# Setting the causal mask of an attention on GpSimd, after the exponential, in place of a mask matmul

**Profile.** One profiled execution on the slowest core, in us unless ns is written; L12 is line 12 of the kernel. 1 busy time (PEld: TensorE's weight loads), 2 busy tenths in 40 slices (PEclk: granted clock), 3 DMA queues, 4 the chain that ended last, 5 costly groups with the idle time before them and its releaser, 6 DMA issues. The chain is left out here.

```text
span 2748.9 us, 67671 instructions
## 1 busy us (share of the span) xinstructions
PE 2500.2 (91%) x26848; PEld 1787.8 (65%) x26848; DVE 1949.9 (71%) x3760; ACT 1279.7 (47%) x1945; POOL 78.4 (3%) x94
## 2 busy tenths in 40 slices
PE   5999888888898984999999999999959999999999
PEld 4777777777777773333333333333249999999998
DVE  6877777777777773987888888888355565656554
ACT  3333333333333320466666666666734445454444
POOL 0000000000000002100000000000060000000000
PEclk9999999999999997999999999999979999999999
DMA  2011000011100001210111101100030101010100
GB/s 73 14 25 25 21 21 21 22 24 26 26 21 21 22 19 53 70 40 24 59 30 38 55 21 50 39 24 13 12 120 23 34 23 36 21 38 19 38 19 27
DMA packets 138282, 90.14 MB, mean 33 GB/s; under 512 B 68544, under 2 KB 130624, under 8 KB 138048
## 3 DMA queue, kind: packets, MB, share of 16 engines
q1 hardware_dynamic: 136448, 81.34, 10.4%
q0 software_dynamic: 1600, 5.24, 0.6%
HBM read 56.89 MB, written 29.36 MB: 31 GB/s over the span
## 5 line engine op out<-in xcount | busy, mean ns | idle before, releaser
L1268 DVE TENSOR_REDUCE a_mx<-a_pm 128x1 f32<-128x512 f32 (+3 forms) x1120 | 709.4, 672 | 146.1 <-PE a_pm L1166 83.9
L1250 ACT ACTIVATE a_pt<-a_sc 128x1024 f32<-128x1024 f32 (+3 forms) x640 | 544.8, 897 | 361.8 <-PE a_sc L1190 189.6
L1166 PE MATMUL a_pm<-a_ka,a_qa 96*128 96x512 bf16 (+3 forms) x1280 | 402.9, 355 | 15.6 <-DMA a_qa<-q_scratch 11.7
L1187 PE MATMUL a_sc<-a_qa,a_ka 98*128 98x512 bf16 (+3 forms) x1280 | 354.5, 349 | 29.8 <-ACT a_pt L1250 18.5
L1166 PEld LDWEIGHTS a_pm<-a_ka,a_qa 96*128 96x128 bf16 x1280 | 123.8, 98 | 306.8 <-DVE a_mx L1268 213.5
L1206 PE MATMUL a_po<-a_pt,a_v_st 128*32 128x512 f32 (+3 forms) x2560 | 300.9, 542 | 0.1
L1793 DVE TENSOR_TENSOR e_h_lo<-v_all,e_h_hi 128x512 fp32r<-128x512 f32 x208 | 146.3, 704 | 189.1 <-ACT e_h_hi L1640 188.0
L1187 PEld LDWEIGHTS a_sc<-a_qa,a_ka 98*128 98x128 bf16 x1280 | 116.7, 98 | 147.7 <-ACT a_pt L1250 58.8
L1638 ACT ACTIVATE v_all<-e_ps 128x512 f32<-128x512 f32 x176 | 103.4, 588 | 125.0 <-PE e_ps L1530 124.3
L1530 PE MATMUL e_ps<-e_h_hi,e_e_l_hi 128*128 128x256 f32 x512 | 147.7, 288 | 0.0
L1530 PE MATMUL e_ps<-e_h_lo,e_e_l_hi 128*128 128x256 f32 x512 | 144.8, 283 | 0.0
(11 more groups left out here) (312 smaller groups left out, 5438.9 us busy)
## 6 DMA issues: line engine op xcount, KB each, us to landing
a_ka<-k_scratch SPq DMA_DIRECT2D x192, 64.0 KB, 2.3
a_qa<-q_scratch SPq DMA_DIRECT2D x192, 64.0 KB, 2.3
o_scratch<-a_o_sb SPq DMA_DIRECT2D x32, 256.0 KB, 2.6
v_all<-o_scratch SPq DMA_DIRECT2D x256, 32.0 KB
q_scratch<-r_q_part SPq DMA_DIRECT2D x192, 32.0 KB, 1.5
k_scratch<-r_k_part SPq DMA_DIRECT2D x192, 32.0 KB, 1.6
r_x_tok<-in_x SPq DMA_DIRECT2D x32, 128.0 KB, 2.1
s_scratch<-r_s_tok SPq DMA_DIRECT2D x32, 128.0 KB, 1.7
```

Source lines behind the costliest of these rows:

```text
L1166: last = mm(out[:, at_:at_ + width], qa[b][0:NP, qc, h0 + i, 128 * (qt % 4):128 * (qt % 4) + 128], ka[b][0:NP, h0 + i, 512 * kc:512 * kc + ...
L1187: last = mm(sc[x][:, y, off:512], ka[b][:, h, 128 * j:128 * j + 128], qa[b][:, qc, h, off:512], start=True, stop=not diag)
L1250: nc.scalar.activation(pt[x][g % 2][:, :, off:512], sc[x][:, :, off:512], ACT.Exp).then_inc(s_p[x], 1)
L1268: ve.tensor_reduce(mx[:, h0:h0 + heads, qt, kc:kc + 1].rearrange("p h o -> p (h o)"), pm[:, k % RING, 0:heads * width].rearrange("p (h w) ...
```

**Old kernel.**

| | us |
|---|---|
| median of 3 runs | 2749.78 |
| lowest and highest run | 2748.95, 2756.04 |
| the profiled execution | 2751.05 |
| its span in the trace | 2748.9 |
| attention, about | 1070 to 1994 |

**Computes.**

```
q = _rms(heads(wq), qn_w)
k = _rms(heads(wk), kn_w)
v = heads(wv)
scores = jnp.einsum('bhqd,bhkd->bhqk', q, k) * HD ** (-0.5)
causal = jnp.tril(jnp.ones((T, T), bool))
scores = jnp.where(causal[None, None], scores, -jnp.inf)
attn = jax.nn.softmax(scores, axis=-1)
ao = jnp.einsum('bhqk,bhkd->bhqd', attn, v)
```

**Change tried.** The mask matmul of the scores goes, with its table. GpSimd runs `affine_select` on the exponentials instead: in the 128 masked columns of both heads of one `x` it keeps the elements whose query is not before their key and writes 0 to the others, in place. `sums` of a diagonal step waits for that (`s_cut`, shown as `a_masked0` and `a_masked1`) and no longer for ScalarE. GpSimd's other work of the phase is put in between: `cut_weights` moves behind the diagonal run of chunk 2 in turn 0, and the copy of a turn's values behind the diagonal run of chunk 0 of the turn before. The mask of the maxima stays.

```
+            for it in range(ITS):
+                for n, s in enumerate(diag_at):
+                    qc, j = STEPS[s]
+                    off = 128 * (j - 4 * qc)
+                    for x in range(2):
+                        pool.wait_ge(s_p[x], it * NS + s + 1)
+                        strip = pt[x][(it * NS + s) % 2][:, :, off:off + 128]
+                        nc.gpsimd.affine_select(strip, strip, [[0, 2], [1, 128]], ALU.is_ge, 0.0, base=0, channel_multiplier=-1
+                                                ).then_inc(s_cut[x], 1)
+                    if j == 4 * qc + 3 and qc == 0 and 1 <= it < ITS - 1:
+                        pool.wait_ge(s_pv, NS * it)
+                        values(it + 1)
+                    if j == 4 * qc + 3 and qc == 2 and it == 0:
+                        cut_weights(nc, pool, io, EARLY, keep["w_hi"], keep["w_lo"], stage, s_raw, s_whi, s_wlo, s_wcut)
...
-                    diag = j >= 4 * qc
                     last = mm(sc[x][:, y, off:512], ka[b][:, h, 128 * j:128 * j + 128],
-                              qa[b][:, qc, h, off:512], start=True, stop=not diag)
-                    if diag:
-                        last = mm(sc[x][:, y, off:off + 128], ident16, neg_kq, start=False, stop=True)
+                              qa[b][:, qc, h, off:512], start=True, stop=True)
...
-                    pe.wait_ge(s_p[x], g + 1)
+                    if s in diag_at:
+                        pe.wait_ge(s_cut[x], it * len(diag_at) + diag_at.index(s) + 1)
+                    else:
+                        pe.wait_ge(s_p[x], g + 1)
...
-            for i, name in enumerate(("ident", "neg_kq", "neg_qk")):
+            for i, name in enumerate(("ident", "neg_qk")):
```

More of the change, by code:

```diff
@@ L1039, in attention_phase @@
         const = lambda name, lo=0, hi=None: cst[:, at[name][0] + lo:(at[name][0] + hi if hi is not None else at[name][1])]
-        cb16 = sb("masks", [128, 3, 128], BF16)
+        cb16 = sb("masks", [128, 2, 128], BF16)
         qa = [sb(f"qa{b}", [NROW, QC, 4, 512], BF16) for b in range(B)]
@@ L1047, in attention_phase @@
         s_raw = [sig(f"raw_weights{i}", 1, 16) for i in range(2)]
-        s_whi, s_wlo, s_cut = sig("weights_hi", 1), sig("weights_lo", 1), sig("weights_cut", 1)
+        s_whi, s_wlo, s_wcut = sig("weights_hi", 1), sig("weights_lo", 1), sig("weights_cut", 1)
         mx = sb("mx", [128, 4, KTS, 4])
@@ L1069, in attention_phase @@
         s_pv, s_o = sig("summed", 1).sem, sig("out_kept", 1).sem
+        s_cut = [sig(f"masked{x}", 1).sem for x in range(2)]
+        diag_at = [s for s, (qc, j) in enumerate(STEPS) if j >= 4 * qc]
         s_max, s_red, s_m, s_mhi = (sig(n, 1).sem for n in ("max_scores", "max_read", "m", "m_hi"))
@@ L1134, in _ @@
             pool.wait_ge(s_kones, 3)
[L1135 to L1140, removed]
+            pool.wait_ge(s_one, 1)
+            for it in range(ITS):
[12 more added lines that the diff above has]
+                        cut_weights(nc, pool, io, EARLY, keep["w_hi"], keep["w_lo"], stage, s_raw, s_whi, s_wlo, s_wcut)
         @block.tensor
@@ L1145, in _ @@
             mm = nc.tensor.matmul
-            ident16, neg_kq, neg_qk = (cb16[:, i, :] for i in range(3))
+            ident16, neg_qk = (cb16[:, i, :] for i in range(2))
             def maxima(ks):
```

**Outcome.** New time over old: 0.9899, so faster.

The median fell from 2749.36 us (4 runs) to 2721.36 us (2717.59 to 2727.49, 4 runs): 28.0 us less, a ratio of 0.9899 with a 95% interval of 0.9882 to 0.9915. The forecast was 2729 us with a range from 2722 to 2785.

A forecast was written before the change was run, and what follows sets the result against it. TensorE was taken to bound nearly the whole attention phase: -29.7 + 2.6 + 3 + 3 = -21.1 us, selects hidden, giving 2729 us for the median. Its own range was 2722 to 2737; the eight-in-ten range was 2722 to 2785.

The forecast's parts named there:

- TensorE sets the pace; a mask costs 0.058 us: Attention phase: TensorE's list sets the pace nearly throughout, so removing 512 mask matmuls at 0.058 us saves 29.7 us.
- The select is hidden outside the end of the phase: Diagonal steps: a last select needs 0.91 us, while TensorE's sums come 1.52 to 1.96 us after the exponential anyway.
- The price of a select: GpSimd, 256 elements: 0.73 us chosen, from the two-input subtraction's rate, between bounds of 0.40 and 1.26.
- rival 2: The select goes element by element through slow code: at 2 us it adds 218 us, giving 2967; chance 0.06.
- What it costs all the same: Losses despite hiding: 3 us for selects in the phase's last steps, 3 us for waits on VectorE over the runs.
- the 11 steps left out of the saving: First run's four steps and the phase's last seven, where TensorE does not set the pace: 2.6 us not saved.
- VectorE took back: Diagonal runs: VectorE has 0.4 us of room left; 0.1 us of waiting per run, 3 us in all, between 0 and some 10.
- The start of the phase: From 1070 to 1160, TensorE works only 66 of 90 us, since loads are awaited.
- nothing lost but part of the tail: Low end of the forecast's own range, 2722 us; its high end, 2737, has VectorE taking back 10.
- Edits at no cost: Dropped cast, moved `cut_weights` and value copies, next phase's load, GpSimd and VectorE slowing each other: all counted as nothing.
- 1: Dearer select makes GpSimd the bound of diagonal runs: 2778 us at S = 1.26, slower from 1.15 on; chance 0.20.
- 3: TensorE's freed time is eaten by select waits (S 0.9 to 1.15) or VectorE at the ring: about 2750 us; chance 0.11.

The follow-up runs named there:

- a2_no_mask_no_select: The changed kernel without its selects, scores left unmasked and sums waiting for ScalarE: 2720.17 us, ratio 0.9892 to the kernel before; phase 882.9 us.
- a3_mask_and_select: The changed kernel with the mask matmul and its table put back beside the selects: ratio 0.9997 to the kernel before; phase 911.8 us.
- c1_half_reduce_after: The changed kernel with VectorE's reduces over half of their columns: phase 871.2 us, 12.5 us off the changed kernel's.
- c2_half_reduce_before: The kernel before with VectorE's reduces over half of their columns: phase 897.9 us, 13.0 us less than before.
- b2_select_three_times: The changed kernel with each select done three times on its strip: phase 959.9 us, 76.2 us longer than in the changed kernel.
- a1_after_again: The changed kernel again, no edit, in five more rounds: 2724.33 us against 2752.36 for the kernel before; recorded ratio 0.9909.

**Why the prediction was right, and where it was wrong.**

- **TensorE sets the pace; a mask costs 0.058 us.** Right: -27.2 us without them and +25.6 with as many again, of 29.7 either way. The run of turn 4 shown above became 0.84 us shorter, of 0.93.
- **The select is hidden outside the end of the phase.** Right: `a2_no_mask_no_select` and `a3_mask_and_select` put its whole cost at 0.9 to 1.0 us, in turn 7.
- **The price of a select**, 0.73 us, was too high: 0.406. That is the copy's rate: (0.406 - 0.193) / 256 = 0.83 ns an element. The subtraction was the wrong neighbour to choose; why it is so much dearer, no run tells. The Trainium skill (GPSIMD Engine Reference, section "Performance pitfalls for Q7 kernels") gives 2.03 cycles for a body that compares and selects, from which the prediction estimated 0.63 us, too much as well, and 1.03 when it is unrolled by two. At that page's 1.2 GHz the measured 0.83 ns are 1.0 cycle, so the trace agrees with the unrolled rate. The 12 cycles for branching on data, cited beside rival 2 from the Trainium skill (GPSIMD Engine Reference, section "Elementwise — side-by-side cycle accounting"), are not what this instruction takes.
- **The step that failed is "What it costs all the same"** with the 11 steps left out of the saving: the sum took 2.6 + 3 + 3 = 8.6 us off the 29.7, and 2.5 were due. Turn 7 gained 1.6 of the 3.2 us that its 56 masks are priced at. Of the 1.6 lost, 1.0 went to the selects (`a2_no_mask_no_select`), for which I had 3, by S = 0.73; 0.6 is lost without selects too, where TensorE and ScalarE take turns, and I had 1.6 for those seven steps. VectorE took back 0.5 us in turns 1 to 6, for which I had 3: with 8.92 us of work in a run of 9.5 (shown above), the ring of three banks still was enough. What I had at nothing is TensorE's waits for ScalarE, which grew by 0.4 us in these turns (13.7 to 14.1). Turn 0 gained 4.3 of 4.2 us, or about 3.4 with the clock alike, and I had left out 0.9 of it. So with the clock alike some 3.2 us were due in place of 8.6.
- **The start of the phase.** The prediction puts TensorE's idle time there down to loads. Loads are some 18 of the 24 idle us, but in the first half of turn 0 VectorE slows TensorE too (`c1_half_reduce_after`, `c2_half_reduce_before`), which a sum of idle times hardly shows.
- **The range** had its low end where "nothing lost but part of the tail", with no room for the scatter of the executions, which is larger than my terms in dispute. (Its upper end, by its own terms, is 2736 and not 2737.) With 2.5 in place of 8.6 the sum would have been 2722.5 for the median; 2721.36 was measured, and 2724.33 in the further runs. On which side of 2722 the median falls is scatter; that the sum took 5 to 6 us too much off the gain is not.
- **Edits at no cost**: right. GpSimd's new order moves nothing, GpSimd and VectorE did not slow each other in this phase (the 256 selects took 0.406 to 0.408 us next to reduces, whose median is 0.691 us before and after), and the next phase waits for its loads as before.
- **Rivals**: 1 needs a select about three times as dear (`b2_select_three_times`), 2 is out, and of 3 VectorE's part is 0.5 us.

**What to carry to other kernels.**

A matmul that only adds a mask costs its columns on the engine that sets the pace, so moving it to an idle engine pays as long as that engine's chain fits into the time by which the pace-setter comes later anyway: read that slack, step by step, from the ends of the producers and the starts of the consumers, before asking what the new operation costs. Small losses should be summed only where a row shows the wait; three deductions of 8.6 us, where about 3 were due, put this forecast off by more than its one real unknown, the price of a select. And measure such a change in the phase that it touches: two traces of the same kernel agreed to 0.1 us there, while whole executions differed by 24.

**What the runs showed of the hardware.**

- The scatter of whole executions arises mostly ahead of the attention. The recurrent phase is the same code in all twelve traces, yet the first maxima start between 1072.8 and 1089.4 us, while turns 1 to 6 of the changed kernel take 637.4 us in both its traces, and from the start of the last sums to the end it is 756.3 to 759.4 us in all twelve. It goes along with TensorE's granted clock: from 0 to 1055 us its mean is 0.98 in the two traces with the earliest start (1072.8 and 1072.9) and 0.96 in the one with the latest (1089.4), and all through turns 1 to 6 it is 1.00, `b2_select_three_times` apart. Among the 23 executions of the kernel before that were measured with `a1_after_again`, the shortest has the highest mean clock (2739.40 us at 0.977), and the two longest have the lowest two (2763.59 at 0.966, 2763.76 at 0.967).
- At the granted clock of 0.50 at which the phase begins (1097 to 1112 in the kernel before), the matmul behind a mask of 128 columns mostly starts 0.107 us after it; at 1.00 it is 0.058.
- A wait of GpSimd for its own select cost 0.068 us, as much as a start after ScalarE's exponential (0.067). Where a select has nothing to wait for, it starts about 0.05 us ahead of the recorded end of the one before: two of 0.406 us took 0.77 in the run shown above.
- TensorE's sums started 0.144 to 0.146 us after the recorded end of the select that they waited for (100 of 107 waits in `b2_select_three_times`); the prediction had taken 0.09.
